# Evictions stored from another DMA queue, attention steps from a table, and a reordered start in a fused projection, attention and feed-forward kernel

### Which function is being tuned?

```python
xn = layernorm(x)                                  # [1, 16384, 4096], no gain or bias
q = einsum('bse,edh->bsdh', xn, Wq) + bq           # d = 128, 32 heads
k = repeat(einsum(xn, Wk) + bk, 4); v = repeat(einsum(xn, Wv) + bv, 4)   # 8 heads each
scores = einsum('bsdh,bseh->bsde', q, k) / sqrt(128)   # 128 x 128 for every token
attn = einsum('bsde,bseh->bsdh', softmax(scores), v)
W = (high and low 4 bits of qweight) * scales[:, None] + zeros[:, None]  # 4096 x 4096
ffn = xn @ W.T + 2 * (xn @ lora_A.T) @ lora_B.T
out = x + attn + ffn
```

### What does the change do?

At the start, the four biases are summed in one row of one partition, stored to DRAM and read back broadcast, instead of being read broadcast and summed after the first stage. The second x tile no longer waits for the first, the raw weights are asked for after both tiles (five buffers, not four), DVE evicts and measures tile 1 ahead of the splits, and GpSimd releases tile 0's buffer ahead of them too. The stores of K and Q go to ACT's queue; V is stored as rows of 1 KB, and its loads are rearranged instead. The first octet of a block is asked for only once the block's predecessor has landed entirely, and the first `wraw` load waits for octet 3. In the third stage `turn_max` moves to slot 6; splits are halved and the attention output is cut in quarters, each in a period of its own by a table; fix-ups of stored rows may come every period instead of every second one.

```diff
-AT_MT = 8
-AT_LONG = 10
+AT_MT = 6
+AT_LONG = AT_MT + 1
...
+def scale_slot(u):
+    s = unit_end(u) + 1
+    return s if (s - S0) % HP in range(1, AT_MT + 1) else phased(s, 2)
...
+def long_slot(p):
+    return S0 + HP * p + AT_LONG
...
+_scaled = {(scale_slot(u) - S0) // HP for u in range(MT, NU)
+           if (scale_slot(u) - S0) % HP > 2}
+def _place(step, first, last):
+    free = [p for p in range(first, last) if p not in STEPS]
+    calm = [p for p in free[:2] if p not in _scaled]
+    p = (calm or free)[0]
+    STEPS[p] = [step]
+    return p
+for _nb in range(2, FNB):
+    _b = 512 * (_nb - 2)
+    _p = -(-(_b + 458 - S0 - AT_LONG) // HP)
+    for _c in range(4, 8):
+        STEPS[_p + _c - 4] = [("split", 8 * _nb + _c, h) for h in range(2)]
+for _m in range(MT):
+    _p = 16 * _m + 19
+    for _i in range(5):
+        _p = _place(("recip", _m) if _i == 0 else ("out", _m, _i - 1), _p + 1, _p + 12)
+for _nb in range(2, FNB):
+    _b = 512 * (_nb - 2)
+    for _c in range(4):
+        for _h in range(2):
+            _p = -(-(_b + 60 + 96 * _c + 40 * _h - S0 - AT_LONG) // HP)
+            _place(("split", 8 * _nb + _c, _h), _p, _p + 9)
+STEP_AT = {long_slot(p): v for p, v in STEPS.items()}
+OUT_AT = {v[1:]: s for s, l in STEP_AT.items() for v in l if v[0] == "out"}
+RECIP_OF = {s: v[1] for s, l in STEP_AT.items() for v in l if v[0] == "recip"}
+OUT_OF = {s: m for (m, i), s in OUT_AT.items() if i == 3}
+SPLIT_AT = {v[1]: s for s, l in sorted(STEP_AT.items()) for v in l if v[0] == "split"}
...
-    _s = max(og_slot(_u % MT) - 14, low_slot(_u) + 27)
+    _o = OUT_AT[_u % MT, _u // MT // 2]
+    _s = max(_o - 14, low_slot(_u) + 27)
     if _load:
         _s = max(_s, _load[-1] + 3)
     if len(_load) >= 2:
-        _s = max(_s, _add[-2] + 9)
+        _s = max(_s, _add[-2] + 13)
     _load.append(_s)
-    _a = max(og_slot(_u % MT) + 2 * HP, _s + 16)
+    _a = max(_o, _s + 16)
     if _add:
         _a = max(_a, _add[-1] + 4)
-    _a = phased(_a, HP + 7, 2 * HP)
+    _a = phased(_a, 7)
+    while _a - 7 in LOW_AT:
+        _a += HP
...
-    vd = nc.dram_tensor("vd", [2048, 1024], BF16, kind="Internal").ap()
+    vd = nc.dram_tensor("vd", [4096, 512], BF16, kind="Internal").ap()
+    bd = nc.dram_tensor("bd", [1, 2048], BF16, kind="Internal").ap()
...
+        rawl = [sb(f"rawl{i}", [128, 1024], I32, TB + off) for i, off in
+                enumerate((16384, 20480, 8192, 12288, 28672))]
+        bqs = sb("bqs", [1, 4096], F32, TB)
+        bks = sb("bks", [1, 1024], F32, TB + 16384)
+        bsum = sb("bsum", [1, 2048], BF16, TB + 75776)
...
-            def kq_store(n):
-                blk_i, r = divmod(n, 16)
-                dst, nb = (kd, blk_i) if blk_i < 2 else (qd, blk_i - 4)
-                e.wait_ge(s_kq, n + 1 if blk_i < 2 else n - 31)
-                e.dma_start(out=dst[r * 128:(r + 1) * 128, nb * 512:(nb + 1) * 512],
-                            in_=stg[:, n % 2, :]).then_inc(s_sg[n % 2], 16)
...
-                    e.wait_ge(s_x[0][3], 16)
...
-            e.wait_ge(s_xn, 2 * MT)
+            e.wait_ge(s_tp, 4 * MT)
+            e.dma_start(out=bias.rearrange("p a n -> p (a n)"),
+                        in_=bd.to_broadcast([128, 2048])).then_inc(s_bl, 16)
+            y_store(14)
+            y_store(15)
             e.wait_ge(s_cp, MT)
-            e.wait_ge(s_tp, 4 * MT)
-            e.dma_start(out=bqraw, in_=bqin.to_broadcast([128, 4096])).then_inc(s_bq, 16)
-            e.dma_start(out=bkraw, in_=bkin.to_broadcast([128, 1024])).then_inc(s_bk, 16)
-            y_store(14)
-            e.wait_ge(s_bias, 4)
+            e.wait_ge(s_wl[3], 16)
             wq_load(0)
             wq_load(1)
-            y_store(15)
-            i = 0
-            for mg in range(8):
-                for _ in range(3):
-                    wq_next(i)
-                    i += 1
-                for n in range(4 * mg, 4 * mg + 4):
-                    kq_store(n)
-            while i < 52:
+            for i in range(64):
...
+                rows = vd.rearrange("(b t c p) n -> b t p c n", b=2, t=4, c=4)
+                for b in range(2):
+                    e.dma_start(out=vt[:, m % 2, 4 * b:4 * b + 4, :],
+                                in_=rows[b, m // 4][:, :, m % 4 * 128:(m % 4 + 1) * 128]
+                                ).then_inc(s_v[m % 2], 16)
...
+                e.wait_ge(s_rl[n], 16)
+                if n == 0:
+                    e.wait_ge(s_bias, 4)
+                elif n == 4:
+                    e.wait_ge(s_dq, 4)
+                src = rawl[RAWL[n]].bitcast(U8)[:, 0:4096:4]
...
+                if half == 1:
+                    e.tensor_scalar(ffw[:, hb % 3, c % 4, 1024:2048], src, 15, None,
+                                    ALU.bitwise_and).then_inc(s_dq, 1)
...
             tile_stats(0)
-            for n in range(4):
-                split_0(n)
             tile_evict(0)
             tile_stats(1)
-            for n in range(4, 8):
+            for n in range(5):
+                split_0(n)
+            tile_evict(1)
+            for n in range(5, 8):
                 split_0(n)
             for m in range(1, MT + 2):
...
-            def attn_out(m, half):
-                e.wait_ge(s_og, 3 * m + 1)
-                if m >= 1 and half == 0:
-                    e.wait_ge(s_ogs, 16 * m)
-                    n_fix = sum(1 for u in FIXUP if u % MT < m)
+            def attn_out(m, i):
+                e.wait_ge(s_og, 5 * m + 1)
+                if m >= 1:
+                    if i == 0:
+                        e.wait_ge(s_ogs, 16 * m)
+                    n_fix = sum(1 for u in FIXUP if (u % MT, u // MT) <= (m - 1, 2 * i + 1))
                     if n_fix:
                         e.wait_ge(s_fx, n_fix)
-                d = slice(64 * half, 64 * half + 64)
...
-                if s - 1 in UNIT_AT:
-                    scale(UNIT_AT[s - 1])
+                for u in SCALE_AT.get(s, ()):
+                    scale(u)
...
-                if s in DEQ_AT:
-                    split(DEQ_AT[s])
-                m = hit(s, og_slot(0), 16 * HP, MT)
-                if m is not None:
-                    attn_recip(m)
-                for half in range(2):
-                    m = hit(s, og_slot(0) + HP * (half + 1), 16 * HP, MT)
-                    if m is not None:
-                        attn_out(m, half)
+                for what, n, *part in STEP_AT.get(s, ()):
+                    if what == "split":
+                        split(n, *part)
+                    elif what == "recip":
+                        attn_recip(n)
+                    else:
+                        attn_out(n, *part)
...
+            for n in range(32):
+                kq_store(n)
...
-                e.dma_start(out=vd[tg * 512:(tg + 1) * 512, h * 128:(h + 1) * 128].rearrange(
-                    "(m p) t -> p m t", p=128),
-                    in_=stg[:, n % 2, :].rearrange("p (m t) -> p m t", m=4)
-                ).then_inc(s_sg[n % 2], 16)
+                e.dma_start(out=vd[(n - 32) * 128:(n - 31) * 128, :],
+                            in_=stg[:, n % 2, :]).then_inc(s_sg[n % 2], 16)
+            for n in range(64, 96):
+                kq_store(n)
...
+            def raw_load_0(n, split):
+                if split:
+                    e.wait_ge(s_dq, split)
+                e.dma_start(out=rawl[RAWL[n]],
+                            in_=qt[n * 128:(n + 1) * 128, :]).then_inc(s_rl[n], 16)
...
+            def oct_landed(o):
+                e.wait_ge(s_wl[o % 6], 16 * (o // 6 + 1))
...
+            e.wait_ge(s_bst, 16)
+            e.memset(l1b, 0.0).then_inc(s_lz, 1)
+            e.wait_ge(s_x[1][2], 16)
+            for n in range(5):
+                raw_load_0(n, 0)
             keep_x(1)
+            e.wait_ge(s_lz, 2)
+            e.dma_start(out=bzl[0:16, :], in_=lorabt[:, 0:512]).then_inc(s_bzl, 16)
+            e.dma_start(out=bzl[16:17, :], in_=zrin[:, 0:512]).then_inc(s_bzl, 16)
+            e.wait_ge(s_dq, 1)
+            e.dma_start(out=abf.rearrange("p k r -> p (k r)"), in_=aaug).then_inc(s_abf, 16)
+            raw_load_0(5, 2)
+            raw_load_0(6, 5)
+            raw_load_0(7, 6)
+            e.wait_ge(s_dq, 8)
...
             for o in range(6, 24):
                 oct_free(e, o - 6)
+                if o % 4 == 0:
+                    oct_landed(o - 1)
                 octet(o)
```

More of the change, by code:

```diff
@@ L83, in low_slot @@
         return -1000
-    ready = unit_end(u) + 6
     if u % MT == MT - 2:
+        ready = scale_slot(u) + 5
         return phased(ready, 0) if ready < S0 + HP * (NH - 1) else unit_end(u) + 18
+    ready = scale_slot(u) + 5
     k = -(-(ready - S0) // (2 * HP)) * 2
     return S0 + HP * max(k, 2) if k <= NH else unit_end(u) + 18
[L92 to L97, removed]
+def long_slot(p):
+    return S0 + HP * p + AT_LONG
+NPER = DENSE // HP + 12
+STEPS = {}
+_scaled = {(scale_slot(u) - S0) // HP for u in range(MT, NU)
[26 more added lines that the diff above has]
```

(140 more changed lines are left out.)

27 lines of the change are left out of this document (removed).

### What does the profiler show before the change?

How to read it: one execution, slowest core, us unless ns; L and a number is a source line. 1 busy time by engine, 2 the same in 40 slices (tenths; PEclk the granted TensorE clock), 3 DMA queues, 4 the chain that set the end, 5 groups by cost and what they waited for, 6 DMA issues and landing times.

```text
span 2051.8 us, 38861 instructions; the slowest of 8 cores (2021.9 to 2051.8 us)
## 1 busy us (share of the span) xinstructions
PE 1899.0 (93%) x13696; PEld 884.3 (43%) x13696; DVE 985.9 (48%) x1366; ACT 454.9 (22%) x499; POOL 618.3 (30%) x585
## 2 busy tenths in 40 slices
PE   1999979797996999999999999999999999999997
PEld 1566434343443444444444444444444443444443
DVE  4677332232433003221566567667666665666552
ACT  2456100000100100000333333333333332333320
POOL 2111100000000000000444454544554564565654
PEclk8999989999998999999999999999999999999999
DMA  6665866638899034411344445445555545455554
GB/s 172 219 227 193 187 203 175 167 138 203 259 254 286 21 100 159 142 62 49 113 126 140 134 140 166 145 142 166 157 154 166 156 143 173 140 158 172 160 149 153
DMA packets 192236, 326.65 MB, mean 159 GB/s; under 512 B 75954, under 2 KB 103986, under 8 KB 180658
## 3 DMA queue, kind: packets, MB, share of 16 engines
q1 hardware_dynamic: 146400, 280.84, 43.4%
q0 software_dynamic: 5264, 29.64, 7.1%
q10 hardware_dynamic: 40386, 13.69, 2.8%
HBM read 253.33 MB, written 87.82 MB: 166 GB/s over the span
## 4 chain that ended last, share of the span: by engine, by line
PE 81%; DMA 10%; DVE 5%; issue 2%; ACT 1%; POOL 1%; SPq 0%; POOLq 0%; DVEq 0%; ACTq 0%
PE pd L678 34%; PE ps L620 20%; PE ps L642 9%; PE ps L600 5%; PE ps L703 4%; PE pa L750 3%; DMA vd<-stg 2%; PE ps L730 2%; DMA kd<-stg 2%; PE ps L587 1%; DVE mx L939 1%; DMA wraw<-wq 1%; DMA xt<-xin 1%; DVE ffw L847 1%; DMA out<-fy 1%
## 5 line engine op out<-in xcount | busy, mean ns | idle before, releaser
L678 PE MATMUL pd<-ffw,xnT 128*128 128x512 fp8e4 x3584 | 843.5, 382 | 0.4 <-DVE tt L964 0.4
L678 PEld LDWEIGHTS pd<-ffw,xnT 128*128 128x128 bf16 x3584 | 319.2, 98 | 360.9 <-issue 10.4
L620 PE MATMUL ps<-ring,xnT 128*128 128x512 bf16 x2048 | 448.8, 382 | 26.5 <-DVE stg L804 25.5
L1050 ACT ACTIVATE et<-ps 128x1024 bf16<-128x1024 f32 x256 | 261.9, 1023 | 683.4 <-PE ps L730 683.4
L939 DVE TENSOR_REDUCE mx<-ps 128x8 bf16<-128x1024 f32 x256 | 313.1, 1223 | 202.6 <-PE ps L703 201.0
L620 PEld LDWEIGHTS ps<-ring,xnT 128*128 128x128 bf16 x2048 | 201.5, 99 | 273.4 <-issue 36.1
L642 PE MATMUL ps<-xnT,ring 128*128 128x512 bf16 x1024 | 229.6, 388 | 33.2 <-ACT stg L1037 22.1
L804 DVE TENSOR_TENSOR stg<-ps,bias 128x512 bf16<-128x512 f32 x64 | 44.1, 691 | 377.3 <-PE ps L620 330.8
L1173 POOL TENSOR_TENSOR qbd<-qst,mask 128x512 bf16<-128x512 bf16 x128 | 134.0, 1047 | 278.0 <-PE ps L730 277.0
L1181 POOL TENSOR_TENSOR xr<-xr,tt 128x512 f32<-128x512 f32 x112 | 146.3, 1307 | 97.5 <-DVE tt L964 97.5
L1173 POOL TENSOR_TENSOR kbd<-kst,mask 128x512 bf16<-128x512 bf16 x128 | 140.2, 1095 | 112.4 <-PE ps L703 105.5
(11 more groups left out here) (67 smaller groups left out, 1242.0 us busy)
## 6 DMA issues: line engine op xcount, KB each, us to landing
wraw<-wq SPq DMA_DIRECT2D x64, 1024.0 KB, 7.2
xt<-xin SPq DMA_DIRECT2D x64, 512.0 KB, 7.9
raw<-qt SPq DMA_DIRECT2D x56, 512.0 KB, 4.7
xr<-xin SPq DMA_DIRECT2D x112, 256.0 KB, 3.4
out<-xr SPq DMA_DIRECT2D x112, 256.0 KB, 2.3
fy<-out SPq DMA_DIRECT2D x75, 256.0 KB, 3.3
out<-fy SPq DMA_DIRECT2D x75, 256.0 KB, 3.4
od<-avs ACTq DMA_DIRECT2D x512, 18.0 KB
```

Of the source, the lines that this page charges most:

```text
L620: ins = e.matmul(ps[:, mm * 512:(mm + 1) * 512], xnT[:, k, m * 128:(m + 1) * 128], ring[:, (oo + 4) % 6 * 8 + kk, :], start=(k == 0), stop ...
L678: ins = e.matmul(pd[u % 3][:, :], xnT[:, k, m * 128:(m + 1) * 128], ffw[:, hb % 3, c % 4, q * 512:(q + 1) * 512].bitcast(FP8), start=(c == ...
L1050: e.activation(et[:, hh * 1024:(hh + 1) * 1024], ps[:, hh * 1024:(hh + 1) * 1024], AF.Exp, scale=INVSQ / (XS * XS)).then_inc(s_ex, 1)
```

### What were the times without the change?

| what | value |
| --- | --- |
| time, median of 3 runs | 2052.64 us (2051.35 to 2056.21) |
| the profiled execution, its own time | 2053.38 us |
| its span, slowest core (core 7); all cores | 2051.8 us; 2021.9 to 2051.8 |
| busy, share of the span | PE 93%, DVE 48%, POOL 30%, ACT 22% |
| TensorE idle, 0 to 75 us (warm cadence from 75) | 48 us |
| TensorE idle, 240 to 640 us (K, V) | 58 us of 400 us |
| TensorE idle, 1100 to 1900 us (attention) | 31.5 us of 800 us |
| last 1024 matmuls of stage two, no stall | 221.0 us, 0.216 us each |
| last matmul of a unit ends | about 2038 us |
| loads `xt<-xin`, 512 KB each, issue to landing | 7.9 us median |

### What was expected?

The prediction took TensorE to bound the kernel, so its idle time counts. Gains of 9 (start), 42 (stage two), 15 (attention) and 3 us (tail) sum to 69 us; it forecast 1980 us, between 1942 and 2016.

### Faster or slower?

Change in run time: -3.3%.

The changed kernel takes 1988.14 us in the median against 2052.13 us for the kernel before in the same runs: ratio 0.9667, 95% interval 0.9626 to 0.9708, so 64 us less. The profiled execution took 1989.26 us, with a span of 1987.7 us on core 1.

A forecast was written before the change was run, and what follows sets the result against it.

The forecast's parts named there:

- 42 us forecast: Stage two: K's stores in their own queue and V's 1 KB rows free `stg` in time, taking 42 us off.
- The first stall, forecast to remain at 9 us: Stage two: the 9.01 us stall waits for three sums of `wraw`, which stay ahead of it, so it remains.
- 15 us net forecast: Attention: single, halved steps remove most of 31.1 us of row-maximum waits, less a loss per period; net 15 us off.
- The loss from the transpose two slots earlier: Attention: moving the transpose two slots earlier leaves 0.14 us, less the weight load, losing perhaps 0.05 us in each of 256 periods.
- the clock: Stage two: each stall also costs clock, 16 matmuls at 0.377 us each against 0.216; some 15 us of slow restarts.
- 9 us off forecast: Start: tiles are loaded and measured sooner, taking 9 us off TensorE's 45.1 us of waits for normalised tiles.
- the same bytes: Start: the first product still needs all eight raw loads, the same bytes, despite the new order.
- 3 us off forecast: Tail: the shorter chain of fix-ups takes 3 us from a 13 us tail.
- The way to a slower kernel: Attention: transpose in slot 6 waits 0.45 us every period, 115 us against 54 gained elsewhere: 2114 us; chance of slower 0.03.

### Why was the prediction right in size, and wrong in the cause of the larger half?

The kernel takes 1988.14 us; 1980 was forecast, between 1942 and 2016. 69 us of gain were forecast (which makes 1984 us) and 64 measured, but not by the terms of the sum. That the sum came so near is in part luck: attention gave 16 us more than forecast, and the start and the tail together 19.5 us less.

**The main cause.** Two things, nearly independent, make the gain. In stage two TensorE stopped because the stores of evicted results landed late, and at the ends of the two blocks of K they landed late because four octets (loads of 1 MB of weights) were asked for within 21 us. With only the waits that space the octets put into the kernel before, the time fell by 1.0% (2030.89 us) and the stage by 18.1 us, and the stalls at those two places were gone on all eight cores; with only those waits taken out of the changed kernel, the stage grew by 28.7 us, from 687.1 to 715.8. In stage three TensorE stopped because VectorE came late with the row maximum; with the new third stage alone the kernel took 2018.99 us, 1.6% less, and the waits for the maximum fell from 31.1 to 3.1 us.

**Stage two: 42 us forecast, 40.3 measured, by another mechanism.** The forecast gave the gain to two parts: K's stores leaving the queue in which they stood behind 1 MB loads, and V's larger pieces. The step that failed is the first: that a store in a queue of its own lands soon. With the stores of K and Q moved alone, the kernel took 0.2% less and the stage 727.5 us against 727.4, the stall of 10.65 us at the end of the first block became one of 8.7, and a store of K still took up to 17.3 us. The second part is real but small: V's rows alone shortened the stage by 6.3 us. The part that does most was read in the diff and given no term. What spoke for it stood in the trace: GpSimd asks for octets at 341.99, 348.90, 355.80 and 362.71 us, and VectorE then waits 15.85 us for a store. The single parts (0, 6.3 and 18.1 us) fall 16 us short of the whole; all but the octets' wait gave 11.6 us, so some 10 us appear only when the waits on octets stand together with the rest: V's waits, 16.7 us in the median of the cores, were 8.8 with its rows alone, 20.8 with the octets' waits alone and 3.5 in the changed kernel.

**The first stall, forecast to remain at 9 us.** It remained and grew to 15.23 us, but the stall right behind it shrank from 5.87 to 1.57 us: over the eight cores the two together have a median of 15.1 us, and had 14.8 before, so here almost nothing was lost or won. The forecast reason, three sums of `wraw` ahead of the first eviction, holds: the last step of the third sum starts at 275.98 us, the eviction at 276.59 and the matmul at 277.42. The octets' waits are not why the first stall grew: its median over the cores was 9.0 us before, 8.0 with these waits alone, 14.0 in the changed kernel and still 12.8 without them there. With K's stores moved alone it was 8.2 us and with V's rows alone 8.3, so the new start is left; no run tried it alone.

**Attention: 15 us net forecast, 31.4 measured.** That halved and single steps would take most of the 31 us of waits away was right, as far as the whole table goes; its parts were not tried one by one. Two terms were mis-sized. The loss from the transpose two slots earlier was set at 13 us, 0.05 us in each period: with the transpose and the long steps put back to slots 8 and 9 and the table kept, the stage was 6.0 us shorter, and periods without a wait by 0.006 us, some 1.5 us in all; most of the rest were waits in a few periods. And the clock had no term here, as it had in stage two. TensorE's waits for VectorE and GpSimd fell by 21.6 us in the median of the cores (29.1 to 7.5); the other 10 us go well with the granted clock, which on core 7 of the kernel before was 0.97, 0.95 and 0.98 in the three stretches of 100 us from 1600 us, by estimate 10 us lost, and 1.00 in the changed kernel from 1100 to 1900 us. That share of the clock is read from the traces; no run tested it by itself.

**The start: 9 us off forecast, 2.2 us on measured.** The second tile was measured sooner, from 27.32 us in place of 35.79, but the raw weights were asked for later and the last split came later. These rows of the changed kernel's timeline show it:

```profile
21.70 1.80 POOL L1174 MEMSET l1b<- 128x2048 bf16 x1 [9.99 <-DMA bd<-bsum]
23.45 2.81 POOL L1139 DMA_DIRECT2D rawl<-qt  x5
...
43.31 0.53 POOL L1139 DMA_DIRECT2D rawl<-qt  x1 [5.93 <-DVE ffw L866]
...
50.46 0.53 POOL L1139 DMA_DIRECT2D rawl<-qt  x1 [6.62 <-DVE ffw L866]
...
57.54 0.69 DVE L864 TENSOR_SCALAR ffw<-rawl 128x1024 uint8<-128x1024 uint8 x1 [2.78 <-DMA rawl<-qt]
58.15 0.69 DVE L866 TENSOR_SCALAR ffw<-rawl 128x1024 uint8<-128x1024 uint8 x1
58.75 4.83 DVE L813 BATCH_NORM_STATS2 stats<-xt 128x6 f32<-128x512 f32 x8
58.98 1.02 PE L632 MATMUL ps<-ffw,xnT 128*128 128x512 fp8e4 x4 [2.73 <-DVE ffw L866]
```

GpSimd waits until 21.70 us for the store of the summed biases and asks for the first raw loads at 23.45 us, where it asked at 15.05 before. The last two raw loads then wait for earlier splits, one round trip each, and the last split ends at 58.84 us, where it ended at 46.89 before. Tile 2's measuring stands behind it in VectorE's order, and the next transposes start at 67.66 us (65.55 before). The bias sums also hold VectorE until 15.88 us, where it began on the first tile at 11.23. The forecast named the eight raw loads as the limit ("the same bytes") and still booked 9 us. That this order is the cause is read from the trace; no run tested it.

**The tail: 3 us off forecast, 5.3 us on measured.** The chain of fix-ups was taken to be shorter. In the changed kernel's timeline SP works through them in order while the last two units are ready, the last feed-forward matmul having ended at 1968.7 us:

```profile
1971.76 0.38 SPq L554 DMA_DIRECT2D out<-fy  x1
...
1974.12 0.34 SPq L549 DMA_DIRECT2D fy<-out  x1
...
1975.08 0.84 SPq L537 DMA_DIRECT2D ogl<-ogd  x2
```

The loads of attention output that the last two units need (`ogl`) go out 6 us after that matmul; in the kernel before they went out at 2039.04 us, 1 us after it. The tail is 19.3 us with the new third stage alone as well (13.8 before), so it belongs to that part.

**The way to a slower kernel** that was named, a wait of 0.45 us in every period, did not come: 4.7 us of waits for the maximum are left in all on the slowest core.

### What carries over to other kernels?

When a small store lands late, look at what all queues have in flight at that moment, not only at what stands ahead of it in its own; here a wait on the large loads took 18 us off the stage and a new queue for the stores took off none. A step moved forward until it meets its data exactly has no slack left (here that cost 4 to 6 us, more of it in waits of a few periods than in each of the 256), so move it only if something waits for it. A stall that grows may have taken over the one right behind it; add the two up (here the sum stayed the same). Give every part of a diff a term of its own, above all a wait that looks like housekeeping.

### What was not expected of the hardware?

A queue of its own did little for a store of 128 KB among octets of 1 MB: up to 17.3 us to landing in ACT's queue against 18.6 us in SP's, with 1.7 us the median in both. Even in the changed kernel one such store took 20.1 us; what counts is whether an eviction waits for it, and there the longest such wait was 6.9 us. And the clock: behind stalls of 9 to 15 us the first 16 matmuls took 6.03 to 6.57 us, 0.38 to 0.41 us each against 0.216 us in the undisturbed stretch, so such a stall cost about 3 us more than its length. In the kernel before the granted clock was 0.50 (1.2 GHz) from 265 to 269 us, while TensorE stood still, 0.58 from 269 to 275 us, during those matmuls, and 1.00 (2.4 GHz) from 290 us. The Trainium skill, page "TensorE: Matmul & The Clock Gate", section "What's actually happening", gives an idle array the lower of two clocks, 1.2 against 2.4 GHz; the trace agrees, with the clock of 0.50 in the stall and most of those matmuls near twice the time.
